# Value biases of two attention stages carried into the output biases, and the first power moved ahead of the masks, in a fused two-layer decoder

### Which function is being tuned?

```python
x = x + _L0_attn_ref(_layernorm(x), Wq, bq, Wk, bk, Wv, bv, Wo, bo, proj)   # random features, 16 heads of 8
x = x + _L0_xattn_ref(_layernorm(x), ctx, ctx, mask, wq, bq, wk, bk, wv, bv, wo, bo)
...
# stage 0
v = split_heads(x @ Wv.T + bv)
...
k_sum = jnp.sum(kf, axis=-2)
d_inv = 1.0 / jnp.einsum('bhnm,bhm->bhn', qf, k_sum)
context = jnp.einsum('bhnm,bhnd->bhmd', kf, v)
out = jnp.einsum('bhnm,bhmd,bhn->bhnd', qf, context, d_inv)
return out.transpose(0, 2, 1, 3).reshape(b, n, e) @ Wo.T + bo
# stage 1
prob = jax.nn.softmax(corr, axis=-1)
hidden = jnp.einsum('bhqk,bhkd->bhqd', prob, vh)      # vh holds bv
return hidden.transpose(0, 2, 1, 3).reshape(B, S, HIDDEN) @ wo.T + bo
```

### Which lines change?

The value products of stages 0 and 1 no longer get a bias. Instead TensorE multiplies the column of the value bias, repeated three times, with the output weights into three rows of PSUM (`value_bias`, once for each of the two stages, ahead of `half_norms` 1 and 2), and VectorE adds these rows to the output bias before that is split. The split at the start (value and output bias of stage 0) goes away. Behind batch 1 the output bias of stage 0 is split (128 columns; before, 256 columns of stage 1's two biases), behind batch 2 the output biases of stages 1 and 3 (256 columns; before, 128). ScalarE copies seven columns of the turned biases in place of two. On GpSimd the first power now stands ahead of the last mask instructions.

```diff
-        bias_c = sb("bias_c", [P, 6])
+        bias_c = sb("bias_c", [P, 9])
...
+        def out_bias(a):
+            return psum[0:3, 7 * BANK + P * (a + 1):7 * BANK + P * (a + 2)]
...
# SyncE, at the start of stage 1's run
-                    sp.wait_ge(bias_ready, 2)
+                    sp.wait_ge(bias_ready, 1)
...
# GpSimd
+            power(0)
             link(nc.gpsimd.memset(blockm[:, :, :], 1.0))
             link(nc.gpsimd.affine_select(out=blockm[:, :, :], in_=blockm[:, :, :], compare_op=ALU.is_ge, fill=0.0,
                                          base=0, pattern=[[-M, HG], [0, D + 1]], channel_multiplier=1))
             link(nc.gpsimd.affine_select(out=blockm[:, :, :], in_=blockm[:, :, :], compare_op=ALU.is_ge, fill=0.0,
                                          base=M - 1, pattern=[[M, HG], [0, D + 1]], channel_multiplier=-1))
             nc.gpsimd.tensor_scalar(half16[:, :], head16[:, :], 0.5, None, ALU.mult).then_inc(consts, 1)
...
             for n in range(B):
-                power(n)
+                if n:
+                    power(n)
                 squares(n)
...
-            pool.wait_ge(bias_ready, 2)
+            pool.wait_ge(bias_ready, 1)
             clear(0)
...
# ScalarE
-            copy(bias_c[:, 4:6], bank(6, 4, 6), columns_ready)
+            copy(bias_c[:, 2:9], bank(6, 2, 9), columns_ready)
...
# VectorE
-            split_bias(nc.vector, link, 2 * P, 4 * P)
-            nc.vector.tensor_copy(bias_w[:, 0:1], bias_p[:, 2 * P:2 * P + 1]).then_inc(bias_ready, 1)
...
                 dve.wait_ge(zq_ready, n + 1)
+                if 0 < n < B - 1:
+                    o = bias_sb[:, (4 * n - 1) * P:4 * n * P]
+                    link(nc.vector.tensor_tensor(o, out_bias(n - 1), o, ALU.add))
...
                 if 0 < n < B - 1:
-                    split_bias(nc.vector, link, (4 + 2 * n) * P, min(6 + 2 * n, 9) * P)
-            nc.vector.tensor_copy(bias_w[:, 0:1], bias_p[:, 2 * P:2 * P + 1]).then_inc(bias_ready, 1)
+                    o = (4 * n - 1) * P
+                    split_bias(nc.vector, link, o, o + n * P)
+            nc.vector.tensor_copy(bias_w[:, 0:1], bias_p[:, 3 * P:3 * P + 1]).then_inc(bias_ready, 1)
...
# TensorE
-            BIAS = {(0, 2): 2, (0, 3): 3, (1, 2): 6, (1, 3): 7, (3, 3): 8}
+            BIAS = {(0, 3): 3, (1, 3): 7, (3, 3): 8}
...
# in pre_v
-                    i = project(bank(4, S + s * P, S + s * P + P), kv[:, s * P:s * P + P], w_sb[:, 4 * a + 2, :],
-                                (a, 2))
+                    i = nc.tensor.matmul(bank(4, S + s * P, S + s * P + P), kv[:, s * P:s * P + P], w_sb[:, 4 * a + 2, :],
+                                         start=True, stop=True)
...
-            pe.wait_ge(bias_ready, 1)
             pre_v(0)
...
# in half_norms
+                if 1 <= n < B - 1:
+                    value_bias(n - 1)
...
+            def value_bias(a):
+                if a == 0:
+                    pe.wait_ge(columns_ready, 1)
+                else:
+                    pe.wait_ge(in_ctx, 48)
+                nc.tensor.matmul(out_bias(a), bias_c[:, 4 * a + 2:4 * a + 3].to_broadcast([P, 3]), w_sb[:, 4 * a + 3, :],
+                                 start=True, stop=True)
...
+                if n == 1:
+                    pe.wait_ge(bias_ready, 1)
                 if n >= 1:
                     tail_b(n - 1)
-                if n == 2:
-                    pe.wait_ge(bias_ready, 2)
```

More of the change, by code:

```diff
@@ L455, in _, with power @@
             link = chain(pool, pool_step)
+            def power(n):
+                pool.wait_ge(var_ready, n + 1)
+                nc.gpsimd.tensor_tensor(rstd[:, :], var_e[:, :], halves[:, 0, 0:2], ALU.pow).then_inc(rstd_ready, 1)
             nc.gpsimd.memset(keys_sb[:, :, :], 0.0).then_inc(zeros_done, 1)
@@ L474, in _ @@
             nc.gpsimd.tensor_scalar(half16[:, :], head16[:, :], 0.5, None, ALU.mult).then_inc(consts, 1)
-            def power(n):
-                pool.wait_ge(var_ready, n + 1)
-                nc.gpsimd.tensor_tensor(rstd[:, :], var_e[:, :], halves[:, 0, 0:2], ALU.pow).then_inc(rstd_ready, 1)
             def squares(n):
```

### What did one profiled run look like?

How to read it: one execution, slowest core, us unless ns; L and a number is a source line. 1 busy time by engine, 2 the same in 40 slices (tenths; PEclk the granted TensorE clock), 3 DMA queues, 4 the chain that set the end, 5 groups by cost and what they waited for, 6 DMA issues and landing times. The chain is left out here.

```text
span 786.9 us, 14564 instructions
## 1 busy us (share of the span) xinstructions
PE 662.3 (84%) x4849; PEld 506.1 (64%) x4849; DVE 603.8 (77%) x2434; ACT 442.1 (56%) x1064; POOL 321.1 (41%) x315
## 2 busy tenths in 40 slices
PE   4869979686949989998879699999879688888998
PEld 2547525344437877877758467665445578888997
DVE  6894677763398999996869877787636689999984
ACT  1333106455046987988987155566655665555562
POOL 3150422911133423333125332222012698888983
PEclk9985559898568999999999999999999899999999
DMA  8000121100197999899634122221000000000000
GB/s 249 4 0 3 29 58 45 41 3 1 45 409 297 381 362 402 327 405 416 232 153 161 48 51 52 59 54 44 5 1 1 1 1 5 4 5 5 4 5 8
DMA packets 38931, 86.07 MB, mean 109 GB/s; under 512 B 3993, under 2 KB 30146, under 8 KB 30664
## 3 DMA queue, kind: packets, MB, share of 16 engines
q0 software_dynamic: 9216, 69.47, 22.5%
q1 hardware_dynamic: 29640, 15.67, 7.5%
HBM read 74.43 MB, written 0.52 MB: 95 GB/s over the span
## 5 line engine op out<-in xcount | busy, mean ns | idle before, releaser
L833 ACT ACTIVATE arena<-arena,hact 128x128 f32<-128x128 f32 x512 | 155.4, 388 | 1.0
L611 POOL TENSOR_TENSOR arena<-arena 128x1024 f32<-128x1024 f32 x64 | 121.1, 1911 | 22.0 <-DVE arena L1296 16.4
L716 ACT ACTIVATE arena<-psum 128x512 f32<-128x512 f32 (+1 forms) x192 | 101.1, 561 | 48.5 <-PE psum L1454 48.0
L1153 DVE CUSTOM_DVE_ANT_0 arena<-arena,fx 128x128 f32<-128x128 f32 x384 | 106.1, 347 | 7.8 <-DMA arena<-tab_q,leaf_no 6.9
L879 ACT ACTIVATE psum<-arena,tneg 128x1024 f32<-128x1024 f32 x64 | 71.5, 1118 | 61.8 <-DVE arena L1296 29.1
L1821 PE MATMUL psum<-arena 128*128 128x128 f32 x688 | 91.1, 294 | 16.4 <-DVE arena L1296 10.0
L967 DVE TENSOR_REDUCE rowmax<-psum 128x2 f32<-128x512 f32 x128 | 81.3, 687 | 23.7 <-PE psum L1436 21.9
L1821 PEld LDWEIGHTS psum<-arena 128*128 128x128 f32 x688 | 87.6, 209 | 18.4 <-DVE arena L1296 11.1
L1713 PE MATMUL psum<-identf,arena 128*128 128x128 f32 x544 | 78.1, 298 | 15.8 <-ACT arena L833 14.8
L1713 PEld LDWEIGHTS psum<-identf,arena 128*128 128x128 f32 x544 | 70.2, 206 | 23.6 <-ACT arena L833 17.0
L1436 PE MATMUL psum<-arena 128*128 128x256 bf16 (+1 forms) x384 | 73.2, 282 | 9.5 <-DVE rowmax L967 8.0
(11 more groups left out here) (233 smaller groups left out, 1198.8 us busy)
## 6 DMA issues: line engine op xcount, KB each, us to landing
arena<-parts SPq DMA_DIRECT2D x144, 64.0 KB
w_sb<-attn_w SPq DMA_DIRECT2D x1, 768.0 KB, 8.0
x<-x_in SPq DMA_DIRECT2D x1, 512.0 KB, 4.2
fx<-ctx_in SPq DMA_DIRECT2D x1, 512.0 KB, 5.2
picked<-mask_in SPq DMA_DIRECT2D x1, 512.0 KB, 6.3
wq_sb<-peer_wq SPq DMA_DIRECT2D x1, 512.0 KB, 7.2
down_sb<-table_down SPq DMA_DIRECT2D x1, 512.0 KB, 8.0
up_sb<-table_up SPq DMA_DIRECT2D x1, 512.0 KB, 8.6
```

The lines of the kernel that those rows point to most:

```text
L611: nc.gpsimd.tensor_tensor(grid[k % 3].rearrange("p (i j) -> p i j", i=PK), sim[:, t, h, :].unsqueeze(2).to_broadcast([P, PK, PK]), sim[:, ...
L716: nc.scalar.activation(probs[k % (2 * HG)][:, 0:w], bank(2 + k % 2, 0, w), ACT.Exp, scale=float(D) ** -0.5).then_inc(probs_ready, 1)
L833: a = nc.scalar.activation(w, w, ACT.Copy, scale=hact[i % 2][:, l:l + 1])
L1153: i = nc.vector.tensor_tensor_reduce(w, w, src, 1.0, r[:, LW * E + l:LW * E + l + 1], ALU.mult, ALU.add, hid[g % 4][:, l:l + 1])
```

### How fast was the old version?

| | |
|---|---|
| median of 3 runs | 787.99 us (785.63 to 791.99) |
| the profiled execution | 788.61 us, its span 786.9 us |
| busy: PE, PEld, DVE, ACT, POOL | 662.3, 506.1, 603.8, 442.1, 321.1 us |
| stage 0 | about the first 100 us |

### What happened to the run time?

The edit saved 0.86% of the run time.

The changed kernel took 781.16 us (median of 6 runs, 779.89 to 787.23), the kernel before 789.78 us (6 runs, 785.63 to 791.99): a ratio of 0.9914, with a 95% interval of 0.9885 to 0.9943. The traced execution of the changed kernel is its slowest, 787.23 us against 788.61 us of the traced one before, so the two traces are only 1.4 us apart at their end; what the median gained has to be looked for along the way.

A forecast was written before the change was run, and what follows sets the result against it. The prediction took VectorE as the bound in the loop. Its terms, 1.0 + 0.3 + 0.3 - 0.3 - 0.9, gave 0.4 us saved of 787.99, so 787.6 us, range 784.0 to 790.8.

The forecast's parts named there:

- The start: Kernel start, up to the first features: early power and freed value product together start them about 1 us earlier.
- the early power: GpSimd's first power, issued ahead of the masks, starts near 7.1 instead of 8.23 us; counted at only 0.3 to 0.4 us.
- the freed value product: At the start: no wait for VectorE until 13.11, 0.2 us; two bias products fewer, about 0.4 us exposed.
- The shorter split of the second batch: VectorE's split shrinks from 256 to 128 columns but gets an add of about 0.28 us; net 0.3 us saved.
- The loss under the clears: Third batch's split: an early step may get caught by GpSimd's clears; 0.1 to 1.3 us lost, likeliest near 0.9.
- The eight bias products of stage 1: TensorE's bias products dropped from the second stage give back perhaps 0.3 us.
- The prediction's way to the slower side: TensorE's 5.50 us gap behind the stalled split lengthens, clock recovers later; 5 us more half clock gives about 790.5 us.

### Why was the prediction wrong?

**Main cause.** The forecast was 787.6 us, 0.4 us less than before, and the kernel came out about 7 us faster. It is faster because the value biases' own work is gone from the path in both stages, and because in stage 1 this moves VectorE's steps by 0.5 us against GpSimd's and so changes how the two meet. Leaving out the value bias of stage 1 alone gave a ratio of 0.9941 (0.9911 to 0.9971), carrying that of stage 0 alone, with the power first, 0.9971 (0.9946 to 0.9995); their product is 0.9912, and the whole change measured 0.9914 and, once more, 0.9924. In microseconds: about 2.7 from stage 0, 1.2 from stage 1's bias products and 2.5 from five small VectorE steps that were held by GpSimd's split of the node biases, 6.4 in all. Moving the first power ahead of the masks adds nothing that shows: alone it gave 0.9976 (0.9948 to 1.0004), and the biases carried without it 0.9925 (0.9893 to 0.9957).

**The start was sized at 1.0 us, and the head start was 2 to 3 us.** This step of the prediction failed: it gave the early power 0.3 to 0.4 us and the freed value product 0.6 us, at unchanged speeds. The power alone moved VectorE's first maxima by 0.44 us, which is what was said. The freed value product did more: with the initial split and the bias products gone the first four feature products took 1.95, 1.95, 2.65 and 2.91 us in four traces, while in four traces with them they took 3.78 us each time. 1.95 us and 3.78 us are the products at the clock's two levels, 2.4 and 1.2 GHz. VectorE's first maxima came at 15.9 to 16.9 us in place of 18.4 to 18.9 us. Closing the 1.06 us gap behind TensorE's first transpose, with the value product still waiting for the split, did not bring it: 3.78 us there too. Two things went from TensorE's work ahead of the features, the wait of 0.22 us and the bias product behind each value product; which of them goes with the later rise was not separated.

**The shorter split of the second batch was sized at 0.3 us saved and saved nothing.** The lead at the maxima ahead of it and behind it was 2.97 and 2.91 us, 2.55 and 2.21 us, 1.95 and 1.63 us in the three traces with both biases carried; in each a subtraction of 0.28 us stood 1.17 us beside GpSimd's product for the squares. This is the same kind of meeting as below.

**The loss under the clears was foreseen rightly, but one execution was taken as the base.** The prediction said that an early step of the third batch's split would be caught by GpSimd's clears and cost 0.1 to 1.3 us. In the changed kernel's first trace the second step was held for 3.50 us, and the lead fell from 2.6 us, at the start of the split, to 1.3 us when VectorE was through with stage 0's four batches. In two other traces with both biases carried the step got through, and only 0.25 us of the lead went in the same stretch. The kernel before, too, varies here: with a stage 0 like its own (in one the power was moved) VectorE was through at 58.69, 59.59, 60.34 and 61.92 us, because the fast products came later or one step of the split was held over both clears, 6.7 us in place of 3.26 us. In the four traces with the initial split gone it was through at 57.04 to 57.80 us. The means, 60.1 and 57.5 us, are 2.7 us apart; the 1.3 us between the first two traces shows half of it.

**The eight bias products of stage 1 were sized at 0.3 us, and two batches' worth of them gave 1.2 us.** They are on the path: TensorE's order puts the value product between scores that ScalarE and VectorE wait for, and from its start to the next scores it took 1.05 us with the bias and 0.44 us without in one batch, 1.05 and 0.54 us in the next. With them left out of the old kernel the lead grew by 1.16 us between 59 and 147 us, where these two batches lie.

**What was missed altogether is a second meeting of VectorE and GpSimd.** The prediction saw VectorE's narrowing stand under GpSimd's clears at 45 us, and did not look for the same thing elsewhere on the timeline. At 148 us the five steps that split the row maxima into bf16 parts took 7.03 us before and 4.49 us after; TensorE waits for them 5.59 and 3.06 us. The prediction has no term for this. The cause was tried: with GpSimd's split of the node biases put behind these steps in the old kernel they took 1.06 us, the trace went from 2.80 us behind to 2.87 us ahead at that place, and the kernel took 0.9957 of the time (0.9930 to 0.9983). Which of the five are held depends on tenths of a microsecond, and the bias products of stage 1 decide it: in the three traces that have them and leave GpSimd's split where it was (the kernel before, that with the power moved, and with stage 0's bias alone carried) the first step came 6.7 us behind the start of GpSimd's split and the five took 7.0 us, in the four without them it came 6.2 us behind and they took 4.5 us, each time to within 0.05 us. One of each: without stage 1's bias products the first of them started at 147.82 us, 0.11 us ahead of GpSimd's 2.11 us product, and got through in 0.17 us; with them it started 0.39 us behind it and stood for 1.76 us.

The page "SBUF — State Buffer" of the Trainium skill, section "SBUF: two separate sides", says that VectorE and GpSimd share a pair of ports by an exclusive lock, which a VectorE step takes if it runs in a two-port mode or, against a GpSimd instruction that reads SBUF, if it has two SBUF inputs. The traces agree: beside GpSimd's memset VectorE's cast of 3x128 stood 3.26 us while its subtraction of two SBUF inputs took 0.28 us; beside a GpSimd product of two inputs the same subtraction took 1.17 us; and an add that reads PSUM took 0.42 us beside GpSimd's 2.12 us product. Which mode a step ran in no run here shows.

**The prediction's way to the slower side** was that TensorE's gap behind the stalled split would lengthen and the clock recover later. The gap did lengthen, from 5.50 to 6.78 us, but from 50 to 125 us the granted clock was 0.59 against 0.54 before, so the half clock did not last longer in this trace.

**What stays open.** The changed kernel's two traced executions lost about 4 us of their lead between 290 and 450 us, with a granted clock of 0.88 and 0.84 between 380 and 450 us against 0.97 before, and both were the slowest of their kernel's runs. The third trace with both biases carried (the power behind the masks) reads 0.85 there and lost 2.5 us between 380 and 453 us. The other four, none with both carried, read 0.93 to 0.95 and lost 1.1 us at most. So the drop stands in three traces of three with the change and in none of five without it, which hints that the change brings it; the cause, and whether the executions that were not traced have it, is open. The medians, 8.6 and 5.8 us lower than before, say that most of the gain stays.

### What carries over to other kernels?

Look through the whole timeline for VectorE steps that take ten times what they take elsewhere and end where a GpSimd instruction ends: a change of one microsecond upstream can release or catch them, and moving the GpSimd work behind the steps takes the matter away. Price a small matmul in a packed TensorE queue by the distance between its neighbours (0.25 to 0.3 us each here) and not by its own record (0.22 us). Where the start of a kernel runs at the clock's lower level, price TensorE's work there at about twice its later time (3.78 against 1.96 us for four feature products), and ask whether the change moves the moment at which the clock rises. Before a term of one or two microseconds is read off a single trace, see whether the stage's end varies by as much from execution to execution.

### What did the runs show of the hardware that was not expected?

The granted clock reads 1.00 from 9 to 19 us in both kernels, while the same four products take 3.78 us in one and 1.95 us in the other. In these traces, at the start of an execution, the durations tell the level, and the column doesn't.

One VectorE cast that meets two GpSimd memsets of 3.5 us, one right behind the other, is either held by one of them (3.26 us, and the next cast 2.81 us by the second) or by both (6.71 and 6.72 us, in two traces of kernels with the same code there).
